# Attention scores and row maxima contracted over 64 of the 128 rows of the matmul array, each in its own half

## The chip, the cores and the metric

The kernel runs on all 8 cores of one Trainium2 chip. Each core computes one of the 8 sequences (512 tokens of width 128) with its own copy of all weights, and the cores exchange nothing. The time is device microseconds (us) of the slowest core.

## The reference, cut to what matters

The reference is a chain of two blocks. Each normalises its input, computes a sequence mixer `s` and a gate `g`, and adds `s * silu(g)` to the input. The gate of block 0 is the part of interest: a multi-head self-attention with 16 heads of width 8, followed by a mixture of 8 experts.

```
qkv = x @ wi.T + bi                                     # x: 512 x 128 per core
scores = einsum('bhqd,bhkd->bhqk', q, k) / sqrt(8)      # 16 heads, 512 x 512 each
attn = softmax(scores)
o = einsum('bhqk,bhkd->bhqd', attn, v) ; out = o @ wo.T + bo
x = layernorm(x + out) ; x = layernorm(x + moe(x))      # 8 experts, top group, top expert
```

Beside it block 0 has a state-space mixer (a short convolution, a gate, a scan), and block 1 has a linear attention and 15 + 2 expert units.

## The kernel before

All five engines run programs that are written out by hand; every wait is on a semaphore, and each engine works strictly in the order of its own program. For TensorE that order is one loop over slots `s = 0 .. END-1`. In each slot it issues, if they are due: one `scores` matmul, one `maxima` matmul, `weighted` matmuls, the projections `stack` (L424), pieces of the state-space mixer (`ssm_at`, L482 to L494), transposes (`shift`, the turn of `oT`, both through L418), the stages behind the attention (`post_at`), and the experts of block 0 (`expert_up` L548, `expert_down` L561).

Attention. The 16 heads stand in 4 groups `g` of 4 heads, and the queries in 2 halves `h` of 256. One item `n` (8 of them) is a group for one half of the queries. Each head has a strip of 32 partitions (head `r` of a group: 32r to 32r+31), 24 of which hold three pieces of the 8 values and 2 more hold the shift. `qs` and `ks` hold queries and keys of all 512 tokens.

- `maxima(i)`, i = 8n + 4t + r, gives for 128 queries of head r the scores against all 512 keys. VectorE reads the row maximum off it (`maximum`, L935). For item 0 it contracts over 24 partitions of the head's strip. For the other 7 items it contracts over all 128 partitions of `qm`, in which GpSimd (`heads`, L1293) has set the strips of the other three heads to zero. Two banks of PSUM, `ps_m`, take turns: matmul i waits until the maximum i-2 is read.
- `shift(n)` turns the eight maxima of an item (made into pieces by GpSimd), VectorE adds them into the rows of `qs` (L942), and GpSimd makes `qx` from it (`shifted`, L1317). `qx` has a strip for each head and zeros in the other three.
- `scores(j)`, j = 8n + 2kt + rp, gives the transposed, shifted scores of 128 keys against 256 queries of the two heads 2rp and 2rp+1, contracted over all 128 partitions. ScalarE takes the exponential (`exps`, L754). Two banks, `ps_t`, take turns: matmul j waits for the exponential j-2.
- `weighted(n, kt)` multiplies the probabilities by the values, four heads in four column strips of 32 of the array (L471). Two of them are issued in every slot with s mod 8 = 5 and 1.
- ScalarE copies the result (`oT`, L883) and TensorE turns it (L418) in the slots with s mod 8 = 3.

Scores run LAG = 16 slots behind maxima: slots 0 to 15 hold maxima alone, 16 to 63 one of each, 64 to 79 scores alone. In those last slots the first experts of block 0 stand between the scores. Inside one slot the order is scores, maxima, weighted, and then everything else. The state-space blocks in the slots 29 to 52 are plain fp32 matmuls of 512 columns, in two passes of two instructions each (`x2` in the trace).

Of the kernel before, what the change touches and what calls it, by code (L numbers as in the profile page):

```python
# [18 lines left out]
P = 128  # L19
# [19 lines left out]
NI = H * NG  # L39
ITEMS = 8  # L40
LAG = 16

# [2 lines left out]
EARLY = 4  # L47
ATT_END = ITEMS * NI + LAG + 6
MOE0 = [[ATT_END + o for o in (-14, -12, -10, -5, -2, 0, 3, 6)],
# [8 lines left out]
SECOND = 4  # L58
SHIFT, OUTPUT = 10, LAG + 10
WEIGHTED = [LAG + 5, LAG + 5, LAG + 9, LAG + 9]  # L60
POST_AT = {"onT": 0, "on_sb": 1, "proj": 2, "r1": 2, "rstd1": 4, "z": 5, "turn2": 6, "x1": 7, "logits": 8, "group": 9,
# [85 lines left out]
def build(nc, d, out):  # L147
    with ExitStack() as ctx:
        def sb(name, shape, dt=F32):
            return ctx.enter_context(nc.sbuf_tensor(name, shape, dt))  # L150
# [28 lines left out]
        rows = sb("rows", [P, len(ROWS), P])  # L179
# [18 lines left out]
        ks = sb("ks", [P, NG, S], F32R)  # L198
        qm = sb("qm", [P, 2, 4, SH], F32R)
        qx = sb("qx", [P, 2, 4, SH], F32R)  # L200
# [56 lines left out]
        ps_m, ps_t = bank[0:2], bank[2:4]  # L257
# [156 lines left out]
        def _(pe):  # L414
# [10 lines left out]

            def maxima(i):

                n, t, r = i // ITEMS, i % ITEMS // 4, i % 4
                h, g = n // NG, n % NG
                if i % ITEMS == 0 and h == 0:  # L430
                    pe.wait_ge(ga.read, ga.full(f"k{g}"))
                    pe.wait_ge(gb.read, gb.full(f"q{g}"))
                if i >= 2:
                    pe.wait_ge(s_read, i - 1)
                if n == 0:
                    q, k = qs[32 * r:32 * r + KS, g, t * P:(t + 1) * P], ks[32 * r:32 * r + KS, g, :]
                else:

                    pe.wait_ge(qm_made, n)
                    q, k = qm[:, n % 2, r, t * P:(t + 1) * P], ks[:, g, :]  # L440
                pe.matmul(ps_m[i % 2][:], q, k, start=True, stop=True).then_inc(s_made, 1)  # L441

            def shift(n):
# [5 lines left out]
            def scores(j):  # L449

                n, kt, rp = j // ITEMS, j % ITEMS // 2, j % 2
                g = n % NG
                if j % ITEMS < 2:
                    pe.wait_ge(qx_made, 2 * n + rp + 1)
                if j == 0:
                    pe.wait_ge(u_read, 2)
                if j >= 2:
                    pe.wait_ge(exp_done, j - 1)
                pe.matmul(ps_t[j % 2][:], ks[:, g, kt * P:(kt + 1) * P], qx[:, n % 2, 2 * rp:2 * rp + 2, :],  # L459
                          start=True, stop=True).then_inc(t_made, 1)  # L460

            def weighted(n, kt):
# [236 lines left out]
            for s in range(END):  # L699
                if 0 <= s - LAG < ITEMS * NI:  # L700
                    scores(s - LAG)
                if s < ITEMS * NI:
                    maxima(s)
# [32 lines left out]
        def _(act):  # L736
# [12 lines left out]
            def exps(j):  # L749
                n = j // ITEMS  # L750
                act.wait_ge(t_made, j + 1)
                if n >= 1:
                    act.wait_ge(pv_done, T * (n - 1) + j % ITEMS // 2 + 1)
                a.activation(probs[:, j % ITEMS, :], ps_t[j % 2][:], ACT.Exp, scale=SCALE).then_inc(exp_done, 1)  # L754
# [114 lines left out]
            for s in range(END):  # L869
                if 0 <= s - LAG < ITEMS * NI:  # L870
                    exps(s - LAG)
# [36 lines left out]
        def _(dve):  # L908
# [21 lines left out]
                                       op0=ALU.add, op1=ALU.subtract).then_inc(uses.read, 1)  # L930

            def maximum(i):
                n, t, r = i // ITEMS, i % ITEMS // 4, i % 4
                dve.wait_ge(s_made, i + 1)
                v.tensor_reduce(nm[:, n % 2, t, r:r + 1], ps_m[i % 2][:], AX, ALU.max, negate=True).then_inc(s_read, 1)  # L935

# [278 lines left out]
            for s in range(END):  # L1215
                if s < ITEMS * NI:
                    maximum(s)
# [23 lines left out]
                if s in SPLIT1:  # L1241
                    i = SPLIT1.index(s)
# [249 lines left out]
```

## Time and profile before

| | |
|---|---|
| time, 3 runs | 199.72 us median (198.68 to 200.1) |
| profiled execution | 199.35 us, of which the slowest core's span is 197.6 us |
| spans of the 8 cores | 193.8, 196.6, 194.1, 194.6, 194.5, 197.6, 196.6, 193.7 us |
| busy on the slowest core (5) | TensorE 167.9, VectorE 138.4, ScalarE 97.1, GpSimd 66.2 us |

A span is the time from the first to the last instruction of a core; 1.75 us of the profiled execution lie around it. PE is TensorE's matmul side, PEld its weight loads, DVE VectorE, ACT ScalarE, POOL GpSimd. "Granted clock" is the share of 2.4 GHz that TensorE was given; it has two levels here, 1.00 (2.4 GHz) and 0.50 (1.2 GHz).

### The profile page before, as it was taken

To read this page: it belongs to the slowest core of one execution; us is meant where nothing else is said; L and a number is where in the kernel's file an instruction comes from. 1 tells how busy PE (TensorE), PEld (TensorE's weight loads), DVE (VectorE), ACT (ScalarE), POOL (GpSimd) and SP (SyncE) were. 2 spreads that over 40 slices of the span, in tenths; PEclk is the share of its full clock that TensorE was granted. 3 is DMA by queue.
4 is the path that set the end of the run, shared out by engine and by line. 5 is a ranking of instruction groups with operands and counts; after the bars stand their busy time and mean duration, and the time that the engine had idled before them with its cause. 6 is when DMAs were issued, how large, how long until landed. Compare 5 with 4: busy or idle time off the path is not lost.

```text
span 197.6 us, 3400 instructions; the slowest of 8 cores (193.7 to 197.6 us)
## 1 busy us (share of the span) xinstructions
PE 167.9 (85%) x1100; PEld 119.7 (61%) x1100; DVE 138.4 (70%) x398; ACT 97.1 (49%) x203; POOL 66.2 (33%) x85
## 2 busy tenths in 40 slices
PE   0179798798989898998899789799977999999981
PEld 0034233354545444555476678689967999899970
DVE  1613669968668668885613487884789879997884
ACT  2025345676555645666787674454742342334420
POOL 1610046999967676263400033110011280000000
PEclk9999958999999999999999999999999999999996
DMA  6999970000000000000000000000000000000000
GB/s 118 287 301 302 336 263 2 0 0 5 3 0 3 0 0 0 3 0 0 0 3 2 0 3 2 0 0 0 3 0 2 3 0 0 3 27 2 5 0 27
DMA packets 4175, 8.42 MB, mean 43 GB/s; under 512 B 807, under 2 KB 3006, under 8 KB 3774
## 3 DMA queue, kind: packets, MB, share of 16 engines
q1 hardware_dynamic: 3726, 7.62, 12.5%
q10 hardware_dynamic: 432, 0.59, 1.4%
q8 instruction: 9, 0.15, 0.3%
q14 instruction: 8, 0.07, 0.1%
HBM read 7.94 MB, written 0.26 MB: 42 GB/s over the span
## 4 chain that ended last, share of the span: by engine, by line
PE 68%; DVE 12%; issue 6%; POOL 5%; ACT 4%; DMA 2%; SPq 0%; DVEq 0%; POOLq 0%; ACTq 0%
PE bank L459 8%; PE bank L471 8%; PE bank L673 6%; PE bank L561 6%; PE bank L548 6%; PE bank L441 6%; PE bank L424 5%; PE bank L418 4%; PE bank L660 3%; PE bank L658 3%; PE bank L659 3%; DMA x_all<-in_x 2%; POOL uc L1331 2%; DVE acc L1187 2%; DVE nm L935 1%
## 5 line engine op out<-in xcount | busy, mean ns | idle before, releaser
L935 DVE TENSOR_REDUCE nm<-bank 128x1 f32<-128x512 f32 x64 | 42.7, 685 | 17.8 <-PE bank L441 17.8
L754 ACT ACTIVATE probs<-bank 128x512 f32<-128x512 f32 x64 | 37.1, 599 | 26.8 <-PE bank L459 26.5
L459 PE MATMUL bank<-qx,ks 128*128 128x512 f32 x64 | 32.4, 511 | 1.2 <-ACT probs L754 0.8
L845 ACT ACTIVATE gel<-bank,vec 128x256 f32<-128x256 f32 x34 | 16.0, 474 | 27.9 <-PE bank L660 27.1
L441 PE MATMUL bank<-ks,qm 128*128 128x512 f32 x56 | 24.5, 440 | 1.4 <-DVE nm L935 1.3
L1270 POOL TENSOR_SCALAR rstd<-mv 128x2 f32<-128x2 f32 x8 | 1.8, 225 | 55.7 <-DVE mv L917 55.7
L673 PE MATMUL bank<-fc,a 128*128 128x128 f32 x120 | 18.9, 280 | 1.6 <-DVE acc L1187 1.6
L1317 POOL TENSOR_TENSOR qx<-qs,vec 128x512 fp32r<-128x512 f32 x16 | 17.1, 1092 | 8.4 <-DVE qs L942 8.4
L459 PEld LDWEIGHTS bank<-qx,ks 128*128 128x128 f32 x64 | 12.0, 188 | 11.5 <-issue 9.7
L1169 DVE SCALAR_TENSOR_TENSOR a<-bank,vec,gel 128x256 f32<-128x256 f32 x34 | 16.3, 480 | 3.7 <-PE bank L660 1.6
L1187 DVE SCALAR_TENSOR_TENSOR acc<-bank,comb,acc 128x128 f32<-128x128 f32 x60 | 18.0, 342 | 0.3 <-PE bank L673 0.2
L561 PE MATMUL bank<-w,hz 128*128 128x128 f32 x128 | 17.2, 277 | 1.2 <-ACT hz L804 1.2
L1293 POOL TENSOR_TENSOR qm<-qs,vec 128x1024 fp32r<-128x1024 f32 x7 | 13.3, 1897 | 14.4 <-DVE qs L929 14.4
L561 PEld LDWEIGHTS bank<-w,hz 128*128 128x128 f32 x128 | 16.3, 191 | 2.5 <-ACT hz L804 2.0
L804 ACT ACTIVATE hz<-bank,vec 128x256 f32<-128x256 f32 x32 | 13.3, 470 | 8.5 <-PE bank L548 5.2
L673 PEld LDWEIGHTS bank<-fc,a 128*128 128x128 f32 x120 | 15.8, 190 | 2.7 <-issue 1.7
L471 PE MATMUL bank<-probs,v_aug 128*32 128x256 f32 x256 | 17.1, 385 | 0.0
L548 PE MATMUL bank<-x1T,w 128*128 128x256 f32 x64 | 16.5, 383 | 0.0
L441 PEld LDWEIGHTS bank<-ks,qm 128*128 128x128 f32 x56 | 10.9, 194 | 9.0 <-DVE nm L935 5.0
L1041 DVE SCALAR_TENSOR_TENSOR acc<-bank,comb,acc 128x128 f32<-128x128 f32 x32 | 9.7, 343 | 8.7 <-PE bank L561 8.4
L548 PEld LDWEIGHTS bank<-x1T,w 128*128 128x128 f32 x64 | 11.2, 190 | 1.2
L747 ACT ACTIVATE stack_a<-bank,vec 128x512 fp32r<-128x512 f32 x8 | 6.2, 776 | 11.4 <-PE bank L424 11.4
(206 smaller groups left out, 322.4 us busy)
## 6 DMA issues: line engine op xcount, KB each, us to landing
w<-in_w SPq DMA_DIRECT2D x2, 1024.0 KB, 10.7
fc<-in_fc SPq DMA_DIRECT2D x1, 1920.0 KB, 16.4
fc<-in_fc SPq DMA_DIRECT2D x1, 960.0 KB, 18.1
rows<-in_rows SPq DMA_DIRECT2D x1, 512.0 KB
x_all<-in_x SPq DMA_DIRECT2D x2, 128.0 KB, 3.9
w_k<-in_w_k ACTq DMA_DIRECT2D x1, 256.0 KB, 4.8
w_q<-in_w_q ACTq DMA_DIRECT2D x1, 256.0 KB, 6.2
w_dt<-in_w_dt SPq DMA_DIRECT2D x1, 256.0 KB, 5.1
```

Of the source, the lines that this page charges most:

```text
L441: pe.matmul(ps_m[i % 2][:], q, k, start=True, stop=True).then_inc(s_made, 1)
L459: pe.matmul(ps_t[j % 2][:], ks[:, g, kt * P:(kt + 1) * P], qx[:, n % 2, 2 * rp:2 * rp + 2, :], start=True, stop=True).then_inc(t_made, 1)
L471: mm = pe.matmul(ps_o[32 * r:32 * r + 32, 0:SH], v_aug[:, kt, 4 * g + r, :], probs[:, 2 * kt + r // 2, r % 2 * SH:(r % 2 + 1) * SH], start ...
L548: mm = pe.matmul(ps_z(k)[:, SH * c:SH * (c + 1)], w1[:, e, c * P:(c + 1) * P], x1T[:, h, :], start=True, stop=True)
L561: mm = pe.matmul(ps_y[k % 2][:, t * P:(t + 1) * P], hz[:, k % 2, c, t * P:(t + 1) * P], w2[:, e, c, :], start=(c == 0), stop=(c == 1))
L673: mm = pe.matmul(ps_y[k % 2][:, t * P:(t + 1) * P], a1[:, k % RING, t * P:(t + 1) * P], w, start=True, stop=True)
L754: a.activation(probs[:, j % ITEMS, :], ps_t[j % 2][:], ACT.Exp, scale=SCALE).then_inc(exp_done, 1)
L845: a.activation(gel[:, k % RING, :], ps_g[k % RING][:, 0:SH], ACT.Gelu, bias=bias).then_inc(gelu_done, 1)
L935: v.tensor_reduce(nm[:, n % 2, t, r:r + 1], ps_m[i % 2][:], AX, ALU.max, negate=True).then_inc(s_read, 1)
L1169: v.scalar_tensor_tensor(out=a1[:, k % RING, :], in0=ps_g[k % RING][:, SH:S], scalar=bias, in1=gel[:, k % RING, :], op0=ALU.add, op1=ALU.m ...
L1187: ins = v.scalar_tensor_tensor(out=sums, in0=ps_y[k % 2][:, t * P:(t + 1) * P], scalar=1.0 if u < 2 else comb1[:, TH * h + t, u - 2:u - 1] ...
L1317: p.tensor_tensor(qx[:, n % 2, 2 * rp:2 * rp + 2, :], q, one.unsqueeze(2).broadcast_to([P, 2, SH]), ALU.mult).then_inc(qx_made, 1)
```

## The change

For the items 1 to 7 `maxima` contracts over the 64 partitions of that half in which the head's strip lies, and `scores` over the 64 partitions of its pair of heads. The heads of the maxima are taken in the order 2, 0, 3, 1, in TensorE's and VectorE's programs. In an even slot scores then use partitions 0 to 63 and maxima 64 to 127, and in an odd slot the other way round. The number of instructions on each engine, the waits and the slots are as before. `qm` and `qx` are still made on all 128 partitions. The sums are over the same non-zero terms.

```diff
+HEADS = [2, 0, 3, 1]
...
             def maxima(i):
-                n, t, r = i // ITEMS, i % ITEMS // 4, i % 4
+                n, t, r = i // ITEMS, i % ITEMS // 4, HEADS[i % 4]
...
                     pe.wait_ge(qm_made, n)
-                    q, k = qm[:, n % 2, r, t * P:(t + 1) * P], ks[:, g, :]
+                    rows = slice(64 * (r // 2), 64 * (r // 2) + 64)
+                    q, k = qm[rows, n % 2, r, t * P:(t + 1) * P], ks[rows, g, :]
...
-                pe.matmul(ps_t[j % 2][:], ks[:, g, kt * P:(kt + 1) * P], qx[:, n % 2, 2 * rp:2 * rp + 2, :],
+                rows = slice(64 * rp, 64 * rp + 64)
+                pe.matmul(ps_t[j % 2][:], ks[rows, g, kt * P:(kt + 1) * P], qx[rows, n % 2, 2 * rp:2 * rp + 2, :],
                           start=True, stop=True).then_inc(t_made, 1)
...
             def maximum(i):
-                n, t, r = i // ITEMS, i % ITEMS // 4, i % 4
+                n, t, r = i // ITEMS, i % ITEMS // 4, HEADS[i % 4]
```

## Rows read from the trace of the kernel before

**Rows 1.** The page, parts 1 and 2: busy times, and the granted clock in 40 slices

```profile
PE 167.9 (85%) x1100; PEld 119.7 (61%) x1100; DVE 138.4 (70%) x398; ACT 97.1 (49%) x203; POOL 66.2 (33%) x85
...
PEclk9999958999999999999999999999999999999996
```

**Rows 2.** The page, part 4: the chain that ended last, by engine

```profile
PE 68%; DVE 12%; issue 6%; POOL 5%; ACT 4%; DMA 2%; SPq 0%; DVEq 0%; POOLq 0%; ACTq 0%
```

**Rows 3.** Busy time by stretch, core 5: stretch, its length, PE busy (instructions), granted clock

```profile
20.40:23.80 3.40, 2.84 (x9) 1.00 1.07 351
23.90:30.60 6.70, 6.24 (x9) 0.50 0.68 229
...
38.00:41.30 3.30, 1.92 (x8) 1.00 0.00 0
42.00:90.00 48.00, 44.94 (x306) 1.00 0.01 2
...
97.00:108.40 11.40, 11.20 (x96) 1.00 0.01 2
```

**Rows 4.** Timeline, core 5, TensorE: start, duration, line, operation, shape, idle before

```profile
62.30 0.40 PE L459 MATMUL bank<-qx,ks 128*128 128x512 f32 x1
62.53 0.40 PE L441 MATMUL bank<-ks,qm 128*128 128x512 f32 x1
63.01 0.47 PE L459 MATMUL bank<-qx,ks 128*128 128x512 f32 x1
63.31 0.43 PE L441 MATMUL bank<-ks,qm 128*128 128x512 f32 x1
63.59 1.02 PE L484 MATMUL bank<-uc,w_dt 128*128 128x512 f32 x2
64.04 0.80 PE L459 MATMUL bank<-qx,ks 128*128 128x512 f32 x1
64.68 0.39 PE L441 MATMUL bank<-ks,qm 128*128 128x512 f32 x1
65.00 1.07 PE L471 MATMUL bank<-probs,v_aug 128*32 128x256 f32 x16
...
66.34 0.40 PE L441 MATMUL bank<-ks,qm 128*128 128x512 f32 x1
66.57 0.38 PE L418 MATMUL bank<-ident,pad 128*128 128x128 f32 x2
...
67.93 0.41 PE L418 MATMUL bank<-ident,oT 128*128 128x128 f32 x2 [0.52 <-DVE qs L942]
```

**Rows 5.** Timeline, core 5, TensorE among the maxima of item 0 (24 rows), at clock 1.00

```profile
20.35 0.50 PE L441 MATMUL bank<-ks,qs 24*128 24x512 f32 x1
20.78 1.12 PE L424 MATMUL bank<-xT,w_q 128*128 128x512 f32 x2
21.84 0.49 PE L441 MATMUL bank<-ks,qs 24*128 24x512 f32 x2
```

**Rows 6.** Timeline, core 5, ScalarE's exponentials and VectorE's addition of the shift

```profile
62.27 1.09 ACT L754 ACTIVATE probs<-bank 128x512 f32<-128x512 f32 x2 [1.06 <-PE bank L459]
...
67.38 0.41 DVE L942 TENSOR_TENSOR qs<-qs,bank 128x256 fp32r<-128x256 f32 x1
```

**Rows 7.** Timeline, core 5, TensorE at clock 0.50

```profile
24.36 0.79 PE L441 MATMUL bank<-ks,qs 24*128 24x512 f32 x1 [0.76 <-DVE nm L935]
25.08 2.08 PE L424 MATMUL bank<-xT,w_k 128*128 128x512 f32 x2
```

**Rows 8.** Timeline, core 5, TensorE where the stretch bound by GpSimd ends

```profile
39.74 0.44 PE L418 MATMUL bank<-ident,pad 128*128 128x128 f32 x2 [1.39 <-POOL pad L1306]
```

**Rows 9.** Timeline, core 5, TensorE in the slots with scores alone

```profile
99.70 0.50 PE L459 MATMUL bank<-qx,ks 128*128 128x512 f32 x1
100.03 1.02 PE L548 MATMUL bank<-x1T,w 128*128 128x256 f32 x4
100.71 0.58 PE L459 MATMUL bank<-qx,ks 128*128 128x512 f32 x1
```

## Prediction

> **What bounds the kernel now.** I read the page first. TensorE is busy 85% of the span, VectorE 70% [rows 1], and 68% of the chain that ended last is TensorE's [rows 2]. That is an average, so I then read busy time by stretch: between 42 and 90 us, where each slot has a scores and a maxima matmul, TensorE is busy 44.94 of 48 us; between 97 and 108.4, where scores stand alone among the experts, 11.20 of 11.40; but between 38.0 and 41.3 only 1.92 of 3.30 [rows 3], because GpSimd's work sets the pace there (TensorE waits 1.39 us for `pad` at 39.74 [rows 8]). So a faster or slower TensorE shows from about 40 us on. The timeline gives what is to be counted: how two neighbouring matmuls follow each other.
>
> **What one pair saves.** A single-pass matmul of 512 columns follows another after 0.23 us (scores at 62.30, maxima at 62.53 [rows 4]), so its columns take 0.21 and its weights are loaded beside the one before. Two matmuls that use different rows of the array run at once: the two 24-row ones at 21.84 are one entry of 0.49 us, as long as a single one (0.50 at 20.35), and what follows comes no later [rows 5]. I take this over to halves of 64 rows: wherever scores and maxima of a slot are both released, the second costs nothing, which is 0.23 us less. Between 41.9 us and 90 there are 42 such pairs, at most 9.7 us.
>
> **What the new neighbours cost.** Before the change scores and maxima have the same form, 128 rows, as the transposes, the state-space blocks and the experts between them. From the maxima at 63.31 over the block at 63.59 (two passes, 0.85) and the scores to the maxima at 64.68 it is 1.37 us, which is 0.21 + 0.85 + 0.21 and 0.1 for pitch: nothing is spent between them [rows 4]. After it they have another form. The price of a change of form can be read among the 24-row maxima of item 0: from the one at 20.35 to the 128-row projection at 20.78 it is 0.43, which is 0.11 for its own weights, 0.21 for its columns and 0.10 empty; the projection then takes until 21.84, 1.06 = 0.11 + 0.85 + 0.10 [rows 5]. So each change of form costs 0.10 in which the array runs empty and 0.10 in which the weights are no longer loaded beside the matmul before: 0.20 us. For 64 rows no row shows it; the bounds are 0 (as between two 128-row neighbours) and 0.21, and I take 0.20, since the 24-row case is the nearer. `weighted` is in another form already (columns of 32), so its neighbours change nothing there. Nothing else is added: no instruction, no wait, no DMA, and the maxima of item 0 only change their order, at no cost because neighbouring ones still use different strips.
>
> The Trainium skill, page TensorEngine Tiling (Array Packing), section Overview, promises "Up to 2×" for a contraction of 64 or less. By that alone, without the 0.20, the sum would be that of the faster rival below.
>
> The Trainium skill, page TensorE: Matmul & The Clock Gate, Part 3, holds that a weight load runs beside matmuls in flight only if the row group differs. Here 128-row matmuls follow each other after 0.23 us with loads in the same rows [rows 4], so the trace disagrees; by that rule two pairs in a row, whose neighbours share a half, would cost 0.1 more each time, about 1 us in all.
>
> **The sum, 41.9 to 91 us.** I walk from one `weighted` to the next. Example: the scores at 63.01 wait for an exponential (0.55 each, two in a row from 62.27 [rows 6]); the one they wait for belongs to the first scores behind `weighted`, which are not earlier than before. So the two pairs ahead of 63.01 bring nothing: their gain becomes waiting. From 63.01: pair done at 63.33, block done 0.20 + 0.85 later at 64.38, next pair at 64.80, `weighted` at 64.90 instead of 65.00. Two pairs gave 0.46, two changes of form took 0.40: 0.1 us gained. Behind this `weighted`, the maxima at 66.34 no longer stand behind their scores, so VectorE's maximum, its addition at 67.38 [rows 6] and the turn at 67.93 [rows 4] are all 0.23 earlier; from there to the next `weighted` two pairs, three changes of form (turn to scores, and both sides of a state-space block) and the one price lost ahead of it leave about nothing. Intervals without a state-space block gain 0.2 to 0.4. Where the block follows `weighted` directly, the first scores come 0.20 later, and with them the exponential, ScalarE's copy of `oT` and the turn; that interval loses 0.35. The eleven intervals between 41.9 and 91.1 give in turn, negative for faster: -0.23, -0.42, -0.04, +0.35, -0.09, -0.06, -0.09, +0.15, +0.10, -0.29, +0.12, together -0.5 us. In all, 32 changes of form are paid (6.4 us) against 42 pairs (9.7), and waits for exponentials and maxima take most of what is left.
>
> **The sum, 91 to 108 us.** Here there are no maxima to pair with. Scores stand between experts and turns, for instance at 99.70 and 100.71 around the expert at 100.03, with TensorE never idle [rows 9, 3]. From 91 to 97 us waits cover most changes of form and two neighbouring scores run together: +0.1. From 97 to 108.4 I count 12 changes of form (each border between scores and an expert block, a turn or the transpose of the router's weights): 12 x 0.20 = 2.4 us, with nothing to hide them. Together 2.5. Everything behind is the same work in the same order, so it moves with it. Switches alone: -0.5 + 2.5 = **+2.0 us**, 201.35 against the profiled 199.35.
>
> **The clock.** The granted clock is 0.50 from 23.9 to 30.6 and 1.00 otherwise, up to the very end [rows 1, 3]. Before it fell, TensorE was busy 2.84 of 3.40 us, but four of the nine matmuls were 24-row ones; between 38.0 and 41.3 it was busy only 1.92 of 3.30, all with 128 rows, and the clock stayed at 2.4 GHz [rows 3, 5]. The engine was the busier one before the fall; what else differs between the two stretches is the rows of the array in use. After the change the thin stretch up to 41.3 holds little but 64-row matmuls. I expect the clock to fall to 1.2 GHz there, and this low spell to lie where TensorE sets the time. There a 512-column matmul takes 0.79 instead of 0.50, the two-pass projection 2.08 instead of 1.12 [rows 7, 5]. An interval of 4.2 us then becomes 5 (its pairs wait for exponentials anyway), one with a state-space block 7: a spell of 3.4 us, half of the one seen, costs 0.9 to 1.4, and one like that seen (6.7) 1.9 to 2.8. I take 2.8 on the slowest core. Sum: 199.35 + 2.0 + 2.8 = 204.15. The profiled execution is 0.37 below the median of the runs, so **204.5 us**.
>
> **Rivals.**
> 1. *Form changes without the clock*: the clock stays high as it did at 38 us. +2.0: 201.7. For it: thin stretches at high clock exist. Against it: the fall behind the 24-row maxima. 25%.
> 2. *Faster*: a change of form between 64 and 128 rows is free, as nothing is spent between 128-row neighbours. Then the same walk gives -5.1 us for the eleven intervals and -0.3 behind, 194.3. It decides by one price: -5.4 + 7.4 x (p / 0.20), which is zero at p = 0.146 us; if only the weight load were hidden (0.10), 198. For it: no row shows a 64-row matmul. Against it: all four borders of the 24-row maxima that I read. 15%.
> 3. *The clock stays low*: with half the rows in use TensorE doesn't bring it back up. Most of 42 to 90 us at 1.2 GHz: each pair of intervals (some 9 us, 5.3 of them in 48) takes at least 2 us more, by the 5 and 7 us above, so 201.7 + 10.6, 212 and more. For it: the same row as for the forecast. Against it: `weighted` and the blocks use all rows, and the clock came back at 30.6 in a stretch of mixed work. 8%.
> 4. *No effect*: the halves don't run together and the borders cost nothing: 199.7. Speaks against it the one entry at 21.84. 2%.
>
> **How the numbers follow.** Forecast 204.5, 50%; its own range 202.5 to 208, by one spell or several. Low end: rivals 1 and the part of 2 with a price above 0.10, 198.5; high end: spells on several stretches, 210. Left out is most of rival 2's better half and rival 3. A measurement of this kernel can tell about 1% (2 us) from no change. Faster by over 1%: 0.12 (most of rival 2). Within 1%: 0.20 (the lower half of rival 1, the rest of 2, rival 4). Slower: 0.68.
>
> **What would show it.** Right: scores and maxima of one slot start within 0.02 us of each other; behind a transpose or block the next scores start 0.2 later than now; 97 to 108.4 grows to about 13.8 us; a granted clock of 0.50 between 36 and 48 us on most cores. Wrong: borders that cost as little as now, or 1.00 throughout. What would break the forecast most is a clock that stays high behind the thin 64-row stretch.

## The result, and the profile after

The changed kernel takes 211.92 us (median of 4 runs, 211.84 to 212.7) against 199.82 for the kernel before (median of 4, 198.68 to 200.1): ratio 1.0607, 95% interval 1.0562 to 1.0651. It is 12.1 us slower; 204.5 were forecast, in a range that ended at 210. The direction was right, the size was not. In the experiments below, runs in which one die stood at a lower granted clock, or that took over 1.5% more than the fastest of the same kernel, are left out of medians and ratios.

The page of the profiled execution (212.7 us), parts 1, 2, 4 and 5; to be read beside [rows 1, 2]:

```profile
span 210.9 us, 3400 instructions; the slowest of 8 cores (203.2 to 210.9 us)
PE 180.4 (86%) x1100; PEld 117.4 (56%) x1100; DVE 137.5 (65%) x398; ACT 97.2 (46%) x203; POOL 66.3 (31%) x85
...
PEclk9999755667599999999658999999999999999996
...
PE 72%; DVE 11%; ACT 6%; issue 6%; DMA 2%; POOL 1%; SPq 0%; DVEq 0%; ACTq 0%
...
L462 PE MATMUL bank<-qx,ks 64*128 64x512 f32 x64 | 31.6, 533 | 4.4 <-ACT probs L757 4.4
L443 PE MATMUL bank<-ks,qm 64*128 64x512 f32 x56 | 28.3, 562 | 2.3 <-DVE nm L938 2.3
```

The other engines are as busy as before (VectorE 137.5 against 138.4). What is new is the line of the granted clock: before it had one dip, here it has two long ones. Maxima are now L443, scores L462, `weighted` L474. The granted clock by core shows that it fell on all cores, and lowest on the slowest one:

```profile
core 1: 203.2 us, clock 0.929
...
core 3: 210.9 us, clock 0.903
core 4: 205.3 us, clock 0.921
```

Busy time by stretch, core 0, one of six on which the low spell lasts 30.7 us:

```profile
24.80:55.40 30.60, 27.78 (x80) 10.34 (x80) 19.95 (x34) 14.00 (x24) 20.19 (x20) 0.50 0.17 60
```

Before the change the same spell began at the same point of the work and lasted 6.7 us on core 5 [rows 3] and 3.4 to 6.8 on the others. On core 3, the slowest, it lasted 17.1 us, came back for 3.4 and 6.8 us between 43.7 and 57.4, and again for 10.2 from 101.8. Busy time by stretch there, core 3:

```profile
43.80:47.00 3.20, 3.20 (x22) 1.37 (x21) 1.23 (x2) 1.39 (x3) 3.20 (x4) 0.50 0.00 0
47.20:50.50 3.30, 2.02 (x14) 0.99 (x16) 3.26 (x6) 2.78 (x5) 2.17 (x5) 1.00 0.03 5
50.70:57.30 6.60, 6.60 (x40) 2.47 (x32) 3.59 (x8) 2.54 (x5) 6.25 (x6) 0.50 0.01 4
```

Its matmuls inside the first spell, and its scores and maxima behind it at 2.4 GHz (start, duration, line, shape):

```profile
28.79 0.79 PE L443 MATMUL bank<-ks,qm 64*128 64x512 f32 x2
30.37 0.79 PE L443 MATMUL bank<-ks,qm 64*128 64x512 f32 x1 [0.78 <-DVE nm L938]
...
44.52 1.93 PE L474 MATMUL bank<-probs,v_aug 128*32 128x256 f32 x16
...
60.78 1.07 PE L474 MATMUL bank<-probs,v_aug 128*32 128x256 f32 x16
61.78 1.13 PE L487 MATMUL bank<-uc,w_dt 128*128 128x512 f32 x2
62.84 0.50 PE L462 MATMUL bank<-qx,ks 64*128 64x512 f32 x1
62.84 0.50 PE L443 MATMUL bank<-ks,qm 64*128 64x512 f32 x1
63.28 0.44 PE L419 MATMUL bank<-ident,pad 128*128 128x128 f32 x2
63.65 0.49 PE L462 MATMUL bank<-qx,ks 64*128 64x512 f32 x1
63.65 0.50 PE L443 MATMUL bank<-ks,qm 64*128 64x512 f32 x1
...
97.71 1.07 PE L474 MATMUL bank<-probs,v_aug 128*32 128x256 f32 x16
```

Read the 2.4 GHz part first. Where both are released, scores and maxima of a slot start at the same time and end together, so such a pair does cost one matmul; this holds for 33 or 34 of the 44 scores between the first and the twelfth `weighted`, and in the others one of the two comes later, most often behind a wait. From the pair at 62.84 to the turn it is 0.44, where 0.23 lay between maxima and turn before (66.34 to 66.57 [rows 4]). From the turn at 63.28 to the next pair it is 0.37, where before it was 0.17, from the turn at 67.93 [rows 4] to these scores on core 5:

```profile
68.10 0.48 PE L459 MATMUL bank<-qx,ks 128*128 128x512 f32 x1
```

Both are longer by 0.20 to 0.21, the price of a change of form that [rows 5] gave. Inside the spell the same kind takes 0.79, as in [rows 7], and `weighted` 1.93 instead of 1.07.

The table sets the prediction's eleven intervals from one `weighted` to the next (medians over the 8 cores, difference to the kernel before in us), and the four behind them, beside what the traces show. The third line is an experiment told below, in which the clock stays high.

| | 1 | 2 | 3 | 4 | 5 | 6 | 7 | 8 | 9 | 10 | 11 | sum | four behind |
|---|---|---|---|---|---|---|---|---|---|---|---|---|---|
| predicted | -0.23 | -0.42 | -0.04 | +0.35 | -0.09 | -0.06 | -0.09 | +0.15 | +0.10 | -0.29 | +0.12 | -0.5 | +2.5 |
| changed kernel | +1.61 | +0.77 | -0.01 | +0.31 | +0.03 | -0.07 | +0.02 | +0.15 | +0.20 | -0.28 | +0.15 | +2.87 | +2.25 |
| same at clock 1.00 | -0.62 | -0.47 | -0.01 | +0.32 | +0.02 | -0.08 | +0.02 | +0.16 | +0.20 | -0.29 | +0.14 | -0.59 | +2.24 |

Where the clock was high, the walk holds to about 0.1 us in every interval from the second on. Interval 1 was forecast at -0.23 and is -0.62 in the third line, -0.01 in experiment 3, where slots 0 to 20 are as before; that the sum of -0.59 comes so near to -0.5 is in part luck. The surplus lies where the clock was low. On core 3 against core 5 of before, from the same landmarks: first maxima to first `weighted` 26.7 instead of 23.0 us, the next three intervals 16.3 instead of 12.8, the next eight 36.9 instead of 36.4, the four behind 22.8 instead of 16.3. Together 14.2 us (the spans differ by 13.3, since the first maxima began 1.0 us earlier here and 0.2 come later), of which pairs and form changes behind the first `weighted` are 1.65 (the third line). The other 12.5 are the clock and the changes of form ahead of the first `weighted`, which the third line doesn't show: nine stand there on core 3, 1.8 us by the 0.20 if none fell into a wait. That leaves an estimate of 10.5 to 12.5 for the clock. On a core with the first spell alone, such as core 0, the same sum is 9.

### The profile page after: what moved, and what is told of

Its sections match the earlier page's. It is cut to its first block, busy times and chain, and to the rows that moved or that the text cites. A ratio compares the mean times of both kernels' runs of the same rounds, so it can differ in the third digit from the quotient of the medians.

```text
span 210.9 us, 3400 instructions; the slowest of 8 cores (203.2 to 210.9 us)
## 1 busy us (share of the span) xinstructions
PE 180.4 (86%) x1100; PEld 117.4 (56%) x1100; DVE 137.5 (65%) x398; ACT 97.2 (46%) x203; POOL 66.3 (31%) x85
## 4 chain that ended last, share of the span: by engine, by line
PE 72%; DVE 11%; ACT 6%; issue 6%; DMA 2%; POOL 1%; SPq 0%; DVEq 0%; ACTq 0%
PE bank L462 10%; PE bank L474 9%; PE bank L425 7%; PE bank L551 6%; PE bank L676 6%; PE bank L564 6%; PE bank L443 5%; PE bank L419 4%; PE bank L661 3%; PE bank L663 3%; PE bank L662 3%; DMA x_all<-in_x 2%; ACT probs L757 2%; DVE nm L938 2%; DVE acc L1190 2%
## 5 line engine op out<-in xcount | busy, mean ns | idle before, releaser
L462 PE MATMUL bank<-qx,ks 64*128 64x512 f32 x64 | 31.6, 533 | 4.4 <-ACT probs L757 4.4
L443 PE MATMUL bank<-ks,qm 64*128 64x512 f32 x56 | 28.3, 562 | 2.3 <-DVE nm L938 2.3
L462 PEld LDWEIGHTS bank<-qx,ks 64*128 64x128 f32 x64 | 12.2, 206 | 26.3 <-issue 17.4
L474 PE MATMUL bank<-probs,v_aug 128*32 128x256 f32 x256 | 21.1, 456 | 0.0
L1320 POOL TENSOR_TENSOR qx<-qs,vec 128x512 fp32r<-128x512 f32 x16 | 17.1, 1091 | 9.3 <-DVE qs L945 9.3
L1172 DVE SCALAR_TENSOR_TENSOR a<-bank,vec,gel 128x256 f32<-128x256 f32 x34 | 16.3, 480 | 3.9 <-issue 2.1
L807 ACT ACTIVATE hz<-bank,vec 128x256 f32<-128x256 f32 x32 | 13.3, 470 | 11.0 <-PE bank L551 7.7
L1296 POOL TENSOR_TENSOR qm<-qs,vec 128x1024 fp32r<-128x1024 f32 x7 | 13.3, 1895 | 15.6 <-DVE qs L932 15.6
L551 PE MATMUL bank<-x1T,w 128*128 128x256 f32 x64 | 18.2, 412 | 0.0
L564 PEld LDWEIGHTS bank<-w,hz 128*128 128x128 f32 x128 | 16.3, 191 | 2.7 <-ACT hz L807 2.0
L443 PEld LDWEIGHTS bank<-ks,qm 64*128 64x128 f32 x56 | 10.9, 215 | 7.7 <-DVE nm L938 4.2
L551 PEld LDWEIGHTS bank<-x1T,w 128*128 128x128 f32 x64 | 11.8, 205 | 2.5 <-issue 1.1
```

The costliest lines, as they stand in the source:

```text
L462: pe.matmul(ps_t[j % 2][:], ks[rows, g, kt * P:(kt + 1) * P], qx[rows, n % 2, 2 * rp:2 * rp + 2, :], start=True, stop=True).then_inc(t_mad ...
L474: mm = pe.matmul(ps_o[32 * r:32 * r + 32, 0:SH], v_aug[:, kt, 4 * g + r, :], probs[:, 2 * kt + r // 2, r % 2 * SH:(r % 2 + 1) * SH], start ...
L551: mm = pe.matmul(ps_z(k)[:, SH * c:SH * (c + 1)], w1[:, e, c * P:(c + 1) * P], x1T[:, h, :], start=True, stop=True)
L564: mm = pe.matmul(ps_y[k % 2][:, t * P:(t + 1) * P], hz[:, k % 2, c, t * P:(t + 1) * P], w2[:, e, c, :], start=(c == 0), stop=(c == 1))
L1172: v.scalar_tensor_tensor(out=a1[:, k % RING, :], in0=ps_g[k % RING][:, SH:S], scalar=bias, in1=gel[:, k % RING, :], op0=ALU.add, op1=ALU.m ...
L1320: p.tensor_tensor(qx[:, n % 2, 2 * rp:2 * rp + 2, :], q, one.unsqueeze(2).broadcast_to([P, 2, SH]), ALU.mult).then_inc(qx_made, 1)
```

## The experiments

All are the changed kernel or the kernel before with one or two lines edited. "Fill" means extra single-pass matmuls into a bank that nobody uses yet, added after `maxima(s)`; their results are overwritten. Times are medians; ratios are to runs of the kernel before on the same chip (199.5 to 199.9 us).

**1. 128 rows for the maxima of item 1.**

```diff
-                    rows = slice(64 * (r // 2), 64 * (r // 2) + 64)
+                    rows = slice(64 * (r // 2), 64 * (r // 2) + 64) if n >= 2 else slice(0, P)
```

> The changed kernel with the maxima of item 1 contracted over all 128 rows again; maxima of the items 2 to 7 and all scores stay on 64 rows. Theory A (the clock fell at about 24 us as it did before the change, but the 64-row maxima of item 1 kept it from coming back): the spell ends at 27 to 31 us as before the change, the way to the fourth weighted loses most of its 6 us, and the time is 202 to 204 us; a second fall around 40 us is possible, since scores begin on 64 rows at 36 us, and would cost 1 to 3 us more. Theory B (form changes and pairs are what costs, whatever the clock): only the few form changes of item 1 go, 210 to 212 us.

Measured: 207.10 us, ratio 1.0338 (1.0257 to 1.0419). Busy time by stretch, core 7:

```profile
25.60:32.40 6.80, 6.41 (x13) 3.25 (x12) 5.53 (x10) 3.31 (x5) 3.38 (x5) 0.50 0.44 152
32.50:39.20 6.70, 5.15 (x19) 2.44 (x17) 5.96 (x11) 4.85 (x8) 6.40 (x8) 1.00 0.00 0
39.20:56.20 17.00, 16.22 (x78) 6.05 (x74) 8.97 (x17) 7.62 (x14) 13.27 (x17) 0.50 0.01 2
```

The first spell ended after 3.4 to 6.8 us on all cores, as before the change: what kept it going was the 64-row maxima of item 1. But a second one followed, from 37 to 42 us, for 3.4 to 17.1 us, and on three cores another at 45 to 47, after 3.4 us at 2.4 GHz. The clock can thus be lost in both places, and two cores lost it once more near 97 us. The time is 3 us above the upper end of what I expected.

**2. Fill on 128 rows, fill on 32 rows, and fill in the kernel before.**

```diff
                     maxima(s)
+                if 2 <= s < 21:
+                    pe.wait_ge(v_read, 1)
+                    for _ in range(2):
+                        pe.matmul(ps_o[:], ks[0:128, 0, 0:P], ks[0:128, 0, :], start=True, stop=True)
```

> The changed kernel with two extra single-pass matmuls of 512 columns on all 128 rows in each of the slots 2 to 20, into a bank that is not yet in use (their results are overwritten). 38 x 0.21 = 8 us of added TensorE work, most of it in waits for GpSimd and VectorE. Theory A (rows in use keep the clock up): clock 1.00 throughout the attention, and the time falls although work is added: 202 to 206 us. Theory B (the clock has nothing to do with the rows in use or with the loss): the added work and its form changes make it slower still, 213 to 218 us.

Measured: 207.69 us, ratio 1.0408 (1.0347 to 1.0469).

> The same extra matmuls, as many columns, at the same places, but over 32 rows only. If the rows in use decide, as theory A has it, the clock stays at 0.50 from about 23 us into the fifties as in the changed kernel, and the time is 212 to 216 us. If busy time alone decides, it is as with 128-row fill, 202 to 206 us.

Measured: 217.31 us, in one run; the three others took 222.08 to 222.87. All are above what either theory expected.

> The kernel before with the same 128-row extra matmuls: the control for their own cost. The spell of 3.4 to 6.8 us at 0.50 between 23 and 31 us should go, which gives back up to 2 us, against up to 2 us for the extra work: 198 to 202 us. The difference between this and the changed kernel with the same fill is the price of the change at the high clock; the prediction's walk says +2.0 us, rival 2 (free form changes) says -5.4.

Measured: 201.59 us, ratio 1.0105 (1.0036 to 1.0173).

The granted clock of fill128_after, then of fill32_after, in 40 slices, and at last busy time by stretch on the latter's core 1:

```profile
PEclk9999999999999999999999979999999999999997
```

```profile
PEclk9999995555899999999956999999999999999997
```

```profile
31.60:55.50 23.90, 23.90 (x60) 9.20 (x58) 8.86 (x14) 7.71 (x13) 10.97 (x11) 0.50 0.00 1
55.60:106.00 50.40, 44.93 (x318) 20.36 (x316) 36.80 (x74) 30.00 (x58) 31.32 (x41) 1.00 0.01 1
```

This is the experiment that separates the theories. The same number of matmuls with the same columns, at the same places: on 128 rows the clock stays at 2.4 GHz through the whole attention and the kernel is 4 us faster although it does 38 matmuls more; on 32 rows the engine is busy all of 23.9 us at 1.2 GHz and the kernel is 5 us and more slower than without fill. Idle time isn't what separates them either, since the engine was busy throughout. What differs is the rows of the array in use, and with them which neighbours a fill matmul shares a form with or can run beside; these two were not varied apart. One thing is not as I expected: with 32-row fill the clock fell at 30.5 to 35.5 us and not at 22 to 25, so that fill delayed the fall.

With fill in both kernels the difference is 6.1 us, and not the 2.0 that I wanted to read from it, because fill has form changes of its own: from slot 8 on every 128-row fill of the changed kernel stands between 64-row matmuls. The way from the first maxima to the first `weighted` is 28.2 us there and 24.2 with fill in the kernel before. Most of this 4.0 is laid to the fill; the change's own borders there are in it, and no run tells the two apart. Behind it stand the -0.59 (-0.44 against fill128_before) and +2.24 of the table. And behind the attention, at 116 to 118 us, four of the eight cores of fill128_after, the slowest among them, lost the clock for 3.4 us, against one core of fill128_before; the way from the last `weighted` to the end was 92.0 us on them instead of 90.2 to 90.3.

**3. 64 rows from slot 21 on, and in slots 21 to 63 alone.**

```diff
+ ... if i >= 21 else slice(0, P)          # maxima
+ ... if j >= 5 else slice(0, P)           # scores; in the second kernel: if 5 <= j < 48
```

> The changed kernel with 128 rows in the slots up to 20, for maxima and scores both; 64 rows from slot 21 on (from the first weighted). No extra work. Theory A (the spell was held and repeated by the thin 64-row stretch up to about 41 us; behind it the form changes cost what the prediction's walk says): the clock behaves as before the change, 0.50 for 3.4 to 6.8 us between 23 and 31 us and 1.00 up to about 90, and the time is 201 to 202.5 us, unless the stretch at 95 to 110 us sees another fall on some core, as core 3 did in the changed kernel (then up to 5 us more). Theory B (64-row matmuls anywhere in the attention bring the clock down): 206 us or more.

Measured: 204.92 us (203.48 to 205.66), ratio 1.026 (1.0191 to 1.0329).

> As halves_21_79, and the 16 scores behind the last maxima (slots 64 to 79) on 128 rows as well, so that 64 rows stand only where scores and maxima pair up. Theory A: the form changes between scores and experts go, 2.4 us less than halves_21_79, 198.5 to 200 us, and no fall of the clock near 100 us. If the 2.4 us had another cause, it is the same as halves_21_79.

Measured: 200.32 us, ratio 1.0043 (1.0004 to 1.0083), 0.3 us above what I expected.

Busy time by stretch of the first, core 3:

```profile
40.60:90.00 49.40, 43.22 (x310) 19.12 (x309) 37.58 (x72) 28.96 (x56) 34.59 (x43) 1.00 0.01 1
...
94.00:104.00 10.00, 9.22 (x44) 4.00 (x44) 2.24 (x14) 4.69 (x12) 0.98 (x1) 0.50 0.01 2
```

With 128 rows up to slot 20 the clock before 90 us is as it was before the change, and from 41 to 90 us pairs of 64-row matmuls run at 2.4 GHz throughout. From the first `weighted` on that is the same program as in experiment 1, where core 7 entered it at 1.2 GHz and stayed there for 15 us. So the same work ran at either clock, and the state in which it was entered went with the difference. It is no firm rule: in experiment 1 three cores were back at 2.4 GHz for 3.4 us among the pairs and lost it again, as core 3 of the changed kernel did at 50.6. The fall at 91 to 94 us came on six of the eight cores of the profiled execution, for 10.2 to 13.7 us, in the slots where scores stand alone; I had named it as a possibility and not as the rule. It doesn't come each time: in the run of 203.48 us no core's mean clock was under 0.972, where it is 0.974 at the least in the profile of the kernel before, and fill128_after has the same 64-row scores there and lost the clock on no core before 116 us. In the second kernel, with 128 rows there, it is absent on all cores, and the time falls by 4.6 us: 2.2 of form changes, and the rest is laid to the clock. The remaining pairs bring nothing over the eleven intervals (sum +0.02: -0.47 in interval 2 and -0.28 in 10, against +0.31, +0.21, +0.16, +0.15 elsewhere).

**4. The price of scores among experts, at the high clock.** fill128_after with `if j < 48 else slice(0, P)` for the scores.

> fill128_after, whose clock stays at 1.00, with the last 16 scores (slots 64 to 79) on 128 rows. The form changes between scores and experts go: by the prediction's count (12 x 0.20 and 0.1) 2.4 to 2.5 us, by the traces so far 2.2 us less than fill128_after (207.7), 205.2 to 205.5. If 64-row scores among experts cost nothing by themselves, 207.7.

Measured: 205.34 us, ratio 1.0285 (1.0233 to 1.0336), 2.35 us less than fill128_after; in the trace the four intervals fall from +2.24 to 0.

**5. The order of the heads.** fill128_after with `HEADS = [0, 1, 2, 3]`.

> fill128_after with the heads of the maxima in the order 0, 1, 2, 3, so that in two of every four slots scores and maxima use the same half. Theory A: in these slots the maxima start 0.23 us behind the scores again, with the form changes kept; 21 pairs lost in the paired stretch, about half of it in waits: 2 to 4 us slower than fill128_after (207.7), 210 to 211.5. If the order does nothing, 207.7.

Measured: 212.85 us, ratio 1.0675 (1.0625 to 1.0724), 5.2 us more than fill128_after and above the expected range. TensorE, core 4:

```profile
77.48 0.49 PE L462 MATMUL bank<-qx,ks 64*128 64x512 f32 x1
77.48 0.50 PE L443 MATMUL bank<-ks,qm 64*128 64x512 f32 x1
77.82 0.39 PE L462 MATMUL bank<-qx,ks 64*128 64x512 f32 x1
78.05 0.39 PE L443 MATMUL bank<-ks,qm 64*128 64x512 f32 x1
```

Where the halves differ (77.48) the two start together, where they agree (77.82, 78.05) the maxima follow after 0.23. The eleven intervals sum to +1.67 instead of -0.59, so the order is worth 2.3 us there, as expected. The rest, which I hadn't expected, lies ahead of them (0.7 us) and in low spells of 3.4 us at 85.0 and 122.6 on core 4, the slowest.

**6. One half of the change alone.** Maxima, or scores, on 128 rows throughout, with 128-row fill.

> fill128_before with only the scores on 64 rows, the maxima on 128: half of the change. Scores and maxima of a slot can't run together and stand in different forms. By the walk, with 0.20 for each change of form: about +1.0 us in each of the 11 intervals between two weighted and +2.2 behind them, 201.6 + 13 = 213 to 216. If the pairs save nothing and forms cost nothing, 201.6.

Measured: 219.12 us, ratio 1.0965 (1.0918 to 1.1012).

> fill128_before with only the maxima of the items 1 to 7 on 64 rows, the scores on 128: the other half. By the walk about +0.9 us in each of the 11 intervals, nothing behind them, and the 3.5 us that the fill's own form changes cost ahead of slot 16 (as in fill128_after): 212 to 216. With free form changes 201.6.

Measured: 215.73 us, ratio 1.0797 (1.0747 to 1.0848). TensorE of the first, core 5:

```profile
76.07 0.49 PE L462 MATMUL bank<-qx,ks 64*128 64x512 f32 x1
76.49 0.50 PE L443 MATMUL bank<-ks,qm 128*128 128x512 f32 x1
76.83 1.02 PE L492 MATMUL bank<-th,w_out 128*128 128x512 f32 x2
```

Nothing runs together, and between 64-row scores and 128-row maxima a change of form is paid: 0.42 from 76.07 to 76.49, against 0.23 for two of one form. The intervals are longer by +9.83 and +8.41 in sum, 0.89 and 0.76 each, where about 1.0 and 0.9 were worked out. With scores only, two cores also lost the clock at 105 to 108 us for 10.2 us, one of them the slowest, which is why that kernel lies above its expected range. The pairing is thus what makes the change bearable at all: it saves nearly as much as the forms cost.

**7. 64 rows only where it pays, and holding the clock.** The slots are those in which the walk has a saving on the path and borders that are free.

```diff
+ ... if i in (22, 23, 24, 25, 26, 28, 29, 42, 60, 61) else slice(0, P)      # scores: j + LAG in the same
```

> 64 rows in ten slots only (22 to 26, 28, 29, 42, 60, 61), where by the walk a pair saves 0.23 us on the path and its borders lie at weighted or in waits; 128 rows everywhere else. Theory A: some 1.2 us less than before the change, 198.5 us (0.5 to 1% faster), clock as before. If pairs save nothing on the path: 199.7, or above it by the form changes.

Measured: 199.24 us, ratio 0.9985 (0.996 to 1.001). In the trace the eleven intervals sum to -0.88 (-0.47, -0.20 and -0.21 in intervals 2, 6 and 10; slots 22 to 25 brought nothing). In the time of the slowest core that is not to be told from no change.

The next two add fill, one matmul a slot, in slots 2 to 7, and in 2 to 7 and 14 to 20; the last has the latter fill and no 64-row matmul.

> halves_chosen with one extra 128-row matmul in each of the slots 2 to 7 (6 in all, 1.3 us of TensorE work, largely in waits for VectorE). If this is enough to keep the clock at 1.00 between 23 and 31 us, the maxima of item 0 end up to 1 us earlier: 198 to 199 us, faster than before the change by 0.3 to 0.8%. If the work costs what the clock gives, 199.3 as halves_chosen.

Measured: 199.14 us, ratio 0.9972 (0.9937 to 1.0008); three further runs, with the low clock on two or three cores, took 201.05 to 201.75 us. In the profile seven cores had no early spell and spans of 191.9 to 195.7 us; the eighth, core 3, lost the clock at 37.7, at 44.5 and at 109.4 us, for 3.4 us each, and took 197.0:

```profile
core 3: 197.0 us, clock 0.968
core 4: 195.7 us, clock 0.995
```

> chosen_light_fill with one extra 128-row matmul in each of the slots 14 to 20 as well (13 in all). If thin stretches are what brings the clock down, it is 1.00 on every core from 15 to 110 us, the slowest core is no longer an odd one, and the time is 197.5 to 198.7 us, 0.5 to 1% faster than before the change. If the fill delays the path by what the clock gives, 199.3 to 200.

Measured: 197.99 us, ratio 0.9916 (0.9882 to 0.995): 0.8% faster than the kernel before, with an interval that lies wholly under 1. Its granted clock:

```profile
PEclk9999999999999999999999999999999999999998
```

> The kernel before with the 13 extra 128-row matmuls of chosen_two_fills and no 64-row matmul at all. If clock and pairs add up, it stands 0.9 us (the pairs' share in the traces) above chosen_two_fills: 198.9 us, faster than before the change by about 1 us. If the pairs do nothing for the whole time, 198.0; if they do it all, 199.8.

Measured: 198.84 us, ratio 0.997 (0.9939 to 1.0002). The two parts add up: about 0.9 us from the pairs (198.84 to 197.99; 0.87 in the eleven intervals) and 0.6 to 0.7 from the clock that is held, which alone can't be told from no change.

## Why the prediction was wrong in size

- **What bounds the kernel.** Right: TensorE sets the pace from about 40 us on; the other engines' busy times did not move.
- **A pair saves 0.23 us.** Right: where both are released, scores and maxima start within a few thousandths of a us of each other, and with the halves colliding (experiment 5) the 0.23 is back.
- **A change of form costs 0.20 us.** Right for 64 rows too, though read from 24-row ones. Experiment 4 gives 2.35 us for the scores among the experts where 2.5 were summed.
- **The walk, -0.5 and +2.5 us.** Right but for interval 1: -0.59 and +2.24 at the high clock. Rival 2, the faster one, needed a price under 0.146 and falls with it. Rival 1's sum is what the fifteen intervals give with a clock that stays: 1.65 us instead of 2.0. What the change's borders ahead of the first `weighted` cost at the high clock, which the walk left out, no run shows by itself.
- **The clock.** This is the step that failed: "I take 2.8 on the slowest core". That the clock would be low behind a thin 64-row stretch was right, and experiments 1 to 3 tie it to the 64-row work. The size was not: 10.5 to 12.5 us on the slowest core. Three things were wrong in it. I placed the fall at the end of the thin stretch, about 41 us, and took the spell that stood there before, from 23.9 to 30.6, as settled. In fact it was that spell that didn't end, because the 64-row maxima of item 1 follow directly on it (experiment 1 ends it with that one line). And I took its length, 3.4 to 6.7 us, from a spell that 128-row work had ended, while the low spell of the changed kernel lasted until 51.3 to 55.5 us on seven cores. And an interval of 4.2 us was to become 5 at 1.2 GHz; the first took 5.8, so it cost twice what was summed. That the low clock lasts under 64-row work is what rival 3 described, and it was given 8%; it said too much in duration (most of 42 to 90 us) and comes nearest in mechanism. A further spell where scores stand alone, 10.2 us on the slowest core, was in no case at all. It came on one core of the changed kernel, on six in the profile of experiment 3 and on none of fill128_after, all with 64-row scores there; what decides it stays open.
- **The slowest core.** With a spell that differs from core to core the time is that of the unluckiest one: core 3 had 210.9 us where the other seven had 203.2 to 207.1. The forecast put a spell of the length seen before on the slowest core, and nothing for a core that loses the clock more often than the others.

Two rules of the Trainium skill were named ahead. The "Up to 2×" of the Trainium skill, page TensorEngine Tiling (Array Packing), section Overview, holds for the pair alone (two matmuls in the time of one) and not for the kernel, where the borders took it. The rule of the Trainium skill, page TensorE: Matmul & The Clock Gate, Part 3, that a weight load overlaps only with matmuls of another row group, is contradicted here by 64-row neighbours in the same half that follow each other after 0.23 us (77.82 and 78.05 in experiment 5).

Left open: why a 32-row fill delays the first fall by some 7 us and then doesn't help to end it, which part of a slot's work is decisive for ending a spell, and why some cores lost the clock again. The traces show when it ended, not why on one core sooner than on another.

## What to carry to other kernels

Before rows of the array are given up, count the borders: a pair of half-row matmuls saves one matmul (0.23 us here), and each border to work of another form costs 0.20, so it pays only between borders that exist anyway or lie in waits. Then look at the granted clock in the thinnest stretch and at whatever spell it already has: here 64-row matmuls behind a short spell went with a long one, which cost more than all borders behind the first `weighted` together. Where the clock is lost to thin work, a few full-row matmuls in the waits can be worth their time (0.8% here together with ten chosen slots; the 0.3% of the fill alone can't be told from no change).

## What the runs showed of the hardware

- The granted clock stood at 2.4 GHz with pairs of 64-row matmuls from 41 to 90 us (experiment 3) and at 1.2 GHz for 15 us with the same program, entered low (experiment 1, core 7). After only 3.4 us at 2.4 GHz among such pairs it fell again (core 3 of the changed kernel, at 50.6 us).
- With 32-row fill TensorE was busy 23.90 of 23.90 us and its granted clock was 0.50 all that time (experiment 2, core 1).
- A change of form between 64 and 128 rows cost 0.20 to 0.21 us at 2.4 GHz, in both directions.
- At 1.2 GHz a `weighted` took 1.93 us instead of 1.07, 1.8 times as long, while interval 1 with its waits for exponentials took 5.8 us instead of 4.2, 1.4 times as long.
- 38 extra 128-row matmuls (8 us of columns) made the changed kernel 4.2 us faster.
